# Cross-attention with a mixture-of-experts layer: the score maximum's key blocks cut to 492 or 496 columns

**Profile.** How to read it: one execution, slowest core, us unless ns; L and a number is a source line. 1 busy time by engine, 2 the same in 40 slices (tenths; PEclk the granted TensorE clock), 3 DMA queues, 4 the chain that set the end, 5 groups by cost and what they waited for, 6 DMA issues and landing times.

```text
span 1236.2 us, 26608 instructions
## 1 busy us (share of the span) xinstructions
PE 1122.0 (91%) x10760; PEld 415.8 (34%) x10760; DVE 1077.5 (87%) x1254; ACT 999.8 (81%) x1855; POOL 169.9 (14%) x215
## 2 busy tenths in 40 slices
PE   2777888999999999999999999999999998968997
PEld 1444322222222222222222222222222222434776
DVE  7778799999999999999999999999999970036997
ACT  1564577999999999999999999999999999756442
POOL 5445300000000000000000000000000000002886
PEclk9689699999999999999999999999999999978999
DMA  6422201010101010101021110101010107002100
GB/s 166 118 77 75 64 16 35 24 36 23 43 17 43 16 44 16 43 16 43 19 55 24 36 36 24 36 23 43 17 43 17 31 10 125 1 1 101 69 20 18
DMA packets 48450, 51.51 MB, mean 42 GB/s; under 512 B 23479, under 2 KB 37997, under 8 KB 48199
## 3 DMA queue, kind: packets, MB, share of 16 engines
q1 hardware_dynamic: 47375, 49.75, 15.8%
q10 hardware_dynamic: 952, 0.07, 0.1%
HBM read 38.99 MB, written 10.80 MB: 40 GB/s over the span
## 4 chain that ended last, share of the span: by engine, by line
DVE 52%; PE 28%; issue 5%; SPq 4%; ACT 4%; DMA 3%; POOL 3%; POOLq 0%; DVEq 0%
DVE space L930 45%; PE AC L1293 13%; PE PS L1280 8%; PE PS L1201 5%; POOL probs L588 3%; ACT probs L746 3%; DVE k_op L1087 3%; DMA k_parts<-space 2%; SPq L325 2%; SPq L337 1%; SPq L327 1%; PE PS L1441 1%; DVE x_sb L1074 1%; DMA v_all<-la_parts 1%; DVE mvx L809 1%
## 5 line engine op out<-in xcount | busy, mean ns | idle before, releaser
L746 ACT ACTIVATE probs<-PS 128x512 f32<-128x512 f32 x1600 | 867.6, 595 | 79.2 <-PE PS L1280 62.2
L930 DVE TENSOR_REDUCE space<-PS 128x2 f32<-128x1024 f32 x780 | 857.2, 1176 | 20.4 <-PE PS L1201 19.8
L1293 PE MATMUL AC<-probs,v_head 128*32 128x256 f32 x6400 | 510.1, 393 | 2.8 <-ACT probs L746 0.6
L1280 PE MATMUL PS<-q_exp,k_op 64*128 64x512 bf16 x1600 | 313.6, 388 | 18.1 <-ACT probs L746 13.6
L1201 PE MATMUL PS<-k_op,q_max 64*128 64x512 bf16 (+1 forms) x1560 | 297.0, 377 | 25.7 <-DVE space L930 25.7
L1293 PEld LDWEIGHTS AC<-probs,v_head 128*32 128x32 f32 x6400 | 128.0, 108 | 258.5 <-issue 137.8
L1280 PEld LDWEIGHTS PS<-q_exp,k_op 64*128 64x128 bf16 x1600 | 77.3, 93 | 352.6 <-ACT probs L746 326.8
L1201 PEld LDWEIGHTS PS<-k_op,q_max 64*128 64x128 bf16 x1560 | 89.2, 109 | 70.6 <-DVE space L930 42.9
L588 POOL TENSOR_TENSOR probs<-k_op 128x512 f32<-128x512 f32 x64 | 79.6, 1276 | 135.3 <-ACT k_op L787 134.4
L550 POOL TENSOR_TENSOR mparts_all<-negmax,zero 128x8 bf16<-128x8 f32 x15 | 3.0, 200 | 657.2 <-DVE negmax L938 657.2
L1087 DVE TENSOR_TENSOR k_op<-PS,space 128x1024 f32<-128x1024 f32 x64 | 74.4, 1218 | 13.1 <-PE PS L1429 9.9
(11 more groups left out here) (207 smaller groups left out, 460.9 us busy)
## 6 DMA issues: line engine op xcount, KB each, us to landing
k_op<-k_parts SPq DMA_DIRECT2D x30, 312.0 KB
k_op<-k_parts SPq DMA_DIRECT2D x30, 192.0 KB
k_parts<-space SPq DMA_DIRECT2D x36, 128.0 KB, 2.4
k_op<-k_parts SPq DMA_DIRECT2D x30, 96.0 KB
v_all<-la_parts SPq DMA_DIRECT2D x24, 96.0 KB
space<-lb_parts SPq DMA_DIRECT2D x16, 128.0 KB, 7.3
q_parts<-space SPq DMA_DIRECT2D x7, 256.0 KB, 3.0
q_max<-q_parts SPq DMA_DIRECT2D x32, 56.0 KB
```

The costliest lines, as they stand in the source:

```text
L746: s.activation(probs[:, j % PR, hf * HALF:(hf + 1) * HALF], ST[:, st_bank(h, j, hf), :], ACT.Exp).then_inc(exp_done, 1)
L930: v.tensor_reduce(blockmax_v[par][:, c, kb, :], MU[:, u % 2 * 2:u % 2 * 2 + 2, 0:w], axis=AX.X, op=ALU.max).then_inc(mx_done, 1)
L1280: p.matmul(ST[:, st_bank(h, j, hf), :], k_op[par][rows, j * 128:(j + 1) * 128], q_exp[par][rows, :], start=True, stop=True).then_inc(st_do ...
L1293: ins = p.matmul(AC[32 * q:32 * q + VW, c0:c1], v_head[par][:, j, :], probs[:, j % PR, hf * HALF + c0:hf * HALF + c1], start=(k == 0 and p ...
```

**Old kernel.**

| | before |
|---|---|
| time, median of 3 runs | 1238.63 us (1238.56 to 1238.64) |
| the profiled execution's own time | 1237.88 us |
| its span in the profile | 1236.2 us |
| TensorE matmul (PE) busy | 1122.0 us, 91% |
| VectorE (DVE) busy | 1077.5 us, 87% |
| ScalarE (ACT) busy | 999.8 us, 81% |
| granted TensorE clock, mean of the span | 0.968 |
| share of L930 (pair reduces) in the chain that ended last | 45% |

**Task.**

```python
# x: (1, 1024, 128), ctx: (1, 6404, 96); 16 heads of 8 columns
xn, xfn = layernorm(layernorm(x)), layernorm(ctx)
q = (xn @ q_w + q_b).reshape(1, 1024, 16, 8)
k = (xfn @ k_w + k_b).reshape(1, 6404, 16, 8)
v = (xfn @ v_w + v_b).reshape(1, 6404, 16, 8)
att = einsum('bthd,bnhd->btnh', q, k) / sqrt(8)
x = x + einsum('btnh,bnhd->bthd', softmax(att, axis=2), v).reshape(1, 1024, 128)
x = x + ffn(layernorm(x))   # rms norm, top 2 of 8 experts, each a low-rank change to shared w1, w3, w2 (F = 512)
```

**Patch.** The 6400 keys of the max pass are cut into twelve blocks of 492 columns and one of 496, where before there were twelve of 512 and one of 256. The order of units, their number (52 a head) and the banks stay. A block now may start in one loaded chunk of keys and end in the next; `chunk_from` names the chunk that a block is the first to need. Projection, stores and loads of the keys stay in groups of 512.

```diff
--- before.py
+++ after.py
@@ -85,8 +85,16 @@
     def chunk(c):
         return EDGES[c], EDGES[c + 1] - EDGES[c]
 
+    def max_block(kb):
+
+        step = NM // NB // 4 * 4
+        return kb * step, step if kb < NB - 1 else NM - kb * step
+
+    def chunk_of(kb):
+        return next(c for c in range(NC) if EDGES[c + 1] >= sum(max_block(kb)))
+
     def chunk_from(kb):
-        return EDGES.index(kb * MB) if kb * MB in EDGES else None
+        return chunk_of(kb) if kb == 0 or chunk_of(kb) != chunk_of(kb - 1) else None
 
     def group(g):
         return g * MB, min(MB, NM - g * MB)
@@ -903,7 +911,7 @@
             def first_block(b):
 
                 kb, a = b // TA, (b % 2) * (TA // 2) + b % TA // 2
-                w = min(MB, NM - kb * MB)
+                w = max_block(kb)[1]
                 dve.wait_ge(mb0_done, b + 1)
                 v.tensor_reduce(blockmax[0][:, a, kb:kb + 1], MX[:, mx_bank(b), 0:w], axis=AX.X,
                                 op=ALU.max).then_inc(mx0_done, 1)
@@ -1172,7 +1180,7 @@
             def first_unit(u):
 
                 b, kb, c = 2 * u, u // 4, u % 4
-                n0, w = group(kb)
+                n0, w = max_block(kb)
                 if c == 0:
                     pe.wait_ge(kg_loaded[kb % 2], 64 * (kb // 2 + 1))
                 if b == 0:
```

**Effect.** The kernel now needs 1.1% less time.

| | before | after |
|---|---|---|
| time, median | 1238.64 us (1238.56 to 1239.64, 4 runs) | 1224.16 us (1222.77 to 1227.86, 4 runs) |
| ratio | | 0.989, 95% interval 0.9872 to 0.9908 |
| the profiled execution's own time, span | 1237.88, 1236.2 us | 1224.29, 1222.5 us |
| DVE busy, PE busy, ACT busy | 1077.5, 1122.0, 999.8 us | 1076.7, 1114.6, 1000.5 us |
| one head, from maximum to maximum | 58.37 us | 57.38 us |

The account below looks back on a forecast made before the run. VectorE, almost level with TensorE, was taken to set the pace before and after. From 1238.6 us, minus 15.8 idle, plus 2 allowance, plus 0.4 for the first pass, it forecast 1225.2 us, range 1221 to 1234.

Parts of the forecast that it names:

- The change removes no work.: Max pass: 13 blocks and 52 pair reduces a head before and after, over the same 6400 columns; reduce times cancel.
- 15.8 us of idle time lie on the path.: VectorE's idle time around each head's four short reduces: 8.5 us before short ones, 7.3 before long ones, all removed.
- TensorE's slot takes 1.13 us, and 1.12 after.: Steady heads: V products, scores and one max unit take 1.13 us on TensorE before, 1.12 with even blocks.
- TensorE is now slightly slower than the reduce: In one-unit slots after the change, TensorE takes 1.12 us against 1.10 for VectorE's reduce.
- The 2 us taken off for all heads: Allowance of about 2 us off the gain, for TensorE's slightly slower one-unit slots and the hand-over between heads.
- 52 x 1.10 + 0.2: VectorE's time a head with even blocks, given as 57.3 us, against about 56.5 us for TensorE.
- The first head's pass costs 0.4 us.: First head's max pass ends on 496 columns instead of 256, adding some 0.4 us.
- The rival: block starts at multiples of 492 slow a unit's matmuls by 0.05 us.: Max matmuls on TensorE slow, needing 59.1 us a head, about 1249 us in all; chance of slower 0.06.

**Why the prediction was right, and where it was off.**

**The main cause.** VectorE, which reduces the maxima of heads 1 to 15, has slightly more to do there than TensorE, and in the kernel before it starved at the four short reduces that end each head's max pass. A reduce of 2 x 256 elements lets the next one start after 0.60 us, one of 2 x 512 after 1.131 us, but TensorE, once its lead is used up, delivers a unit only once a slot (the scores and V products of one key tile, and one unit, the matmuls for one reduce), every 1.0 to 1.13 us. Measured from start to start, VectorE lost 1.35 us a head there. Even blocks take the starvation away: heads repeat every 57.38 instead of 58.37 us, and from head 1's maximum to head 15's the trace has 802.4 instead of 815.6 us. With even blocks in the later heads alone the kernel took 1222.9 us, with even blocks in the first head alone 1240.3, against 1237.7 before. With the widths of before and the four short units merely moved apart it took 1231.2 us, and with 500 and 400 columns, short units together, 1223.7 us. So it is short reduces outrunning what TensorE has ready that cost: most with four of 256 columns in a row, less with the four apart, little with four of 400 columns. Equal width is one cure, not the only one.

**"The change removes no work."** Right. In one head VectorE was busy for 57.2 us before and 57.2 after; twelve reduces of 1177 ns for 1217 and one of 1180 for 688 cancel.

**15.8 us of idle time lie on the path.** The place was right and the sum near (13.2 us gained between head 1's and head 15's maximum), but idle time as a profile lists it is not the time lost. Reduces that follow one another at once overlap: their records are 1.217 us long and start 1.131 us apart. A reduce that had to wait does not overlap. By start times the three waits at the short reduces cost 0.29, 0.48 and 0.59 us, 1.35 us a head where the listed gaps add up to 1.07. The Trainium skill, "Perfetto Trace Analysis", section "Per-instruction lifecycle", says of VectorE that a record ends with the acknowledged write, while the next instruction may begin its prefetch once the one before has finished executing. The trace agrees, with 86 ns of overlap at each reduce that did not wait.

**TensorE's slot takes 1.13 us, and 1.12 after.** This step failed. The 1.13 was added up from TensorE's pieces at 538 us, in the second half of a head, where VectorE paced TensorE: at 530.8 us TensorE waits 0.70 us for VectorE, and from there on its units come about 1.13 us apart, VectorE's 1.131 handed on through the full banks. TensorE's own slot is seen in the first half. The starts of its max matmuls before:

```profile
507.60 0.38 PE L1201 MATMUL PS<-k_op,q_max 64*128 64x512 bf16 x2
...
508.71 0.38 PE L1201 MATMUL PS<-k_op,q_max 64*128 64x512 bf16 x2
...
509.82 0.38 PE L1201 MATMUL PS<-k_op,q_max 64*128 64x512 bf16 x2
```

and after:

```profile
515.62 0.37 PE L1209 MATMUL PS<-k_op,q_max 64*128 64x492 bf16 x2
...
516.72 0.37 PE L1209 MATMUL PS<-k_op,q_max 64*128 64x492 bf16 x2
...
517.82 0.37 PE L1209 MATMUL PS<-k_op,q_max 64*128 64x492 bf16 x2
```

1.107 us a slot before, 1.099 after. Before, a reduce (1.131) was slower than a slot and TensorE could win a lead back; after, a reduce (1.090) is 0.009 us faster than a slot, so behind the hand-over, where the lead is used up, VectorE runs at TensorE's 1.099 for 22 units, until the slot with two units. That costs 0.21 us a head, and the hand-over itself 0.30 us where it was 0.13. So the mechanism held ("TensorE is now slightly slower than the reduce"), at less than half of the difference forecast (0.02 us). Sum a head: 1.35 gained, 0.21 and 0.17 given back, 0.97 of the measured 0.99. The 2 us taken off for all heads were too few (0.38 x 14 = 5.3 us). The idle time taken too low made up for it: by start times 18.4 us were gained over these 14 heads (13 x 1.35, and 0.8 in the last, whose fourth short reduce costs nearly the same before and after), and 18.4 - 5.3 = 13.1 of the measured 13.2. These are two errors that nearly cancelled, which is luck. So is the period. The prediction's 52 x 1.10 + 0.2 is 57.4 and not 57.3 us, and it meets the measured 57.38 because a reduce's 1.090 was taken as 1.10: with 1.090 it is 56.9, and the hand-over and the units at TensorE's pace make up the other 0.5.

The hand-over from one head to the next is where TensorE waits once a head, 0.8 us, for ScalarE, which first copies the finished sums out. The row of before:

```profile
504.73 0.39 PE L1280 MATMUL PS<-q_exp,k_op 64*128 64x512 bf16 x2 [0.78 <-ACT probs L746]
```

**The first head's pass costs 0.4 us.** Too small, by a factor of about eight: with even blocks in that pass alone the kernel took 3.2 us more (1.6 to 4.8). (The full change took 1.2 us more than even blocks in the later heads alone, within their intervals.) The estimate lengthened one last reduce. But at that end TensorE and VectorE take turns, and the granted clock is low. The chain of waits of the changed kernel there (start us, us, what):

```profile
127.98 0.58 PE PS L1194 x2
128.56 0.67 DVE space L916
...
129.37 0.62 PE PS L1194 x2
129.99 0.68 DVE space L916
...
130.71 0.60 PE PS L1194 x2
```

and of the kernel before:

```profile
125.68 0.38 PE PS L1186 x2
126.07 1.62 DVE space L908 x3
...
127.73 0.30 PE PS L1186 x2
```

Where the last block was 256 columns wide, a pair of max matmuls takes 0.30 us and a reduce 0.42; with 496 they take 0.54 to 0.62 and 0.67, one behind the other. From the landing of the last keys that TensorE waited for to the first maximum it is 12.2 us before (120.0 to 132.2) and 15.1 after (121.8 to 136.9). The granted clock of the stretch from 124 to 130 us was 0.78 before and 0.50 after, so part of this difference is clock; a pair of max matmuls at 512 columns takes 0.38 us at a full grant (the rows above) and 492 columns take 0.58 here.

The six profiles part the two for the last block. From the start of its first matmuls to the first maximum, the four kernels with 256 columns there took 4.8 to 5.3 us, at a mean granted clock of 0.66 to 0.74. The kernel with the first head alone in even blocks took 6.8 us at 0.68, and the changed kernel 7.5 us at 0.51. So at about the same clock the width costs some 1.5 us, which is almost four times the forecast, and the lower clock 0.7 more. Where the rest of the 3.2 us lies was not separated.

**The rival: block starts at multiples of 492 slow a unit's matmuls by 0.05 us.** It did not come about: TensorE's slot with such a unit became 0.008 us shorter (1.107 to 1.099), where the rival has it 0.05 us longer.

**The total.** Forecast 1225, measured 1224.16 us. Behind the last maximum the profiled execution after was 2.9 us shorter. Of that, 1.0 us comes with the change: head 14's sums are copied out 15.3 us after the last maximum before and 14.3 after, and again 15.3 with the first head alone in even blocks and 14.3 with the later heads alone. The other 1.9 us lie in the last stage, whose code is the same, and no run shows them to be an effect of the change; the mean granted clock behind the last maximum was 0.935 before and 0.945 after. The 2.9 us offset the 2.4 us by which head 1's maximum came later in that profile. So the nearness of 1225 to 1224.16 owes something to this too: the first pass and the last stage were each missed by 2 to 3 us, in opposite directions.

**What to carry to other kernels.**

Where one engine fills a few banks and another empties them at nearly the same rate, count what one unit costs each, and look at the units of odd size: several short ones in a row let the emptying engine run out, and so does a single one where the lead is small, as right after a hand-over. Cut the work evenly, or near evenly, where this loop has reached its steady pace, and keep the short remainder at the end of a serial first pass, where the engines take turns and length counts (3.2 us here). Measure the loss by start-to-start times and not by the listed idle time, and read an engine's own pace in a stretch in which nobody holds it back.

**What the runs showed of the hardware.**

- Pair reduces that do not wait start closer together than they last: 1.131 us apart at 1.217 us each (1024 elements), 1.106 at 1.191 (1000), 1.090 at 1.171 (984), 0.898 at 0.981 (800), 0.598 at 0.68 (512). An element costs 1.04 ns, a reduce 0.065 us besides.
- A slot of TensorE shrank by 0.008 us (1.107 to 1.099) for 20 columns less in a pair of matmuls that run side by side, 0.4 ns a column at a granted clock of 1.00: the pair costs the columns of one. That the new blocks start at multiples of 492 columns added nothing to it that the slot shows.
- The kernel before had a spread of 1234.6 to 1241.1 us over 17 runs of one session, and of 0.1 us over its first 3. The stretch between the maxima repeated within 0.01 us where the program in it was the same (815.56 and 815.55), so it tells theories apart that the whole time cannot.
